# A graph network's batch loop on one core: rows in order of position, the next layer norm moved, the last gates cut in halves

**Trace summary.** One profiled execution on the slowest core, in us unless ns is written; L12 is line 12 of the kernel. 1 busy time (PEld: TensorE's weight loads), 2 busy tenths in 40 slices (PEclk: granted clock), 3 DMA queues, 4 the chain that ended last, 5 costly groups with the idle time before them and its releaser, 6 DMA issues.

```text
span 2518.4 us, 54950 instructions
## 1 busy us (share of the span) xinstructions
PE 2104.4 (84%) x21584; PEld 1354.7 (54%) x21584; DVE 1639.3 (65%) x3549; ACT 1070.6 (43%) x1819; POOL 685.4 (27%) x606
## 2 busy tenths in 40 slices
PE   6968888888888888988888888888879788888897
PEld 5756464545646455564645456464545645455563
DVE  4357757584775758576575847757485775758574
ACT  2456334343534435353344435334343533435342
POOL 1005141322414133241413224141332413133240
PEclk7889999999999999999999999999999999999998
DMA  6422021110302011030201103021110302111020
GB/s 213 125 80 69 9 85 35 55 56 19 102 9 89 30 53 60 18 102 16 83 30 58 53 19 102 9 85 34 51 61 18 102 9 86 35 51 60 17 69 34
DMA packets 81720, 144.35 MB, mean 57 GB/s; under 512 B 9241, under 2 KB 26009, under 8 KB 81434
## 3 DMA queue, kind: packets, MB, share of 16 engines
q1 hardware_dynamic: 77931, 137.72, 17.5%
q10 hardware_dynamic: 3504, 2.79, 0.5%
HBM read 118.78 MB, written 21.70 MB: 56 GB/s over the span
## 4 chain that ended last, share of the span: by engine, by line
PE 35%; issue 25%; DVE 22%; POOL 13%; ACT 3%; DMA 1%; SPq 0%; DVEq 0%; POOLq 0%; ACTq 0%
PE ps L1692 25%; POOL a_lo L1061 10%; DVE spectrum L1391 4%; PE ps L1738 3%; DVE h_lo L1250 2%; POOL spectrum L1047 2%; DVE E L1537 2%; DVE a_hi L1348 2%; DVE c2f L1515 1%; PE ps L1756 1%; DVE a_hi L1342 1%; DVE work L1391 1%; DVE spectrum L1356 1%; DVE spectrum L1388 1%; DVE LT L1537 1%
## 5 line engine op out<-in xcount | busy, mean ns | idle before, releaser
L1061 POOL TENSOR_TENSOR a_lo<-E,a_hi 128x512 f16<-128x512 f32 x256 | 331.3, 1297 | 454.0 <-ACT a_hi L1140 454.0
L1833 PE MATMUL ps<-spectrum,wf_hi 128*128 128x65 f16 x7936 | 410.2, 195 | 47.1 <-DVE work L1388 46.2
L1833 PEld LDWEIGHTS ps<-spectrum,wf_hi 128*128 128x128 f16 x7936 | 392.9, 98 | 69.9 <-DVE work L1388 53.1
L1833 PE MATMUL ps<-spectrum,wf_lo 128*128 128x65 f16 x3968 | 395.4, 195 | 0.0
L1833 PEld LDWEIGHTS ps<-spectrum,wf_lo 128*128 128x128 f16 x3968 | 367.4, 98 | 26.1 <-issue 1.0
L1067 POOL TENSOR_TENSOR a_hi<-h_hi,a_lo 128x512 f32<-128x512 f16 x64 | 73.2, 1164 | 1005.6 <-ACT a_lo L1206 1005.6
L1131 ACT ACTIVATE E<-ps,nsq 128x512 f32<-128x512 f32 x256 | 174.1, 687 | 324.6 <-POOL a_lo L1061 264.9
L1377 DVE SCALAR_TENSOR_TENSOR E<-E,adj 128x512 f32<-128x512 f32 x256 | 176.3, 694 | 161.4 <-ACT E L1131 158.5
L1820 PE MATMUL ps<-a_hi,m_hi 128*128 128x512 f16 x512 | 202.0, 394 | 36.8 <-DVE xc L1388 36.8
L1820 PE MATMUL ps<-a_lo,m_hi 128*128 128x512 f16 x512 | 200.7, 392 | 0.0
L1820 PE MATMUL ps<-a_hi,m_lo 128*128 128x512 f16 x512 | 200.1, 391 | 0.0
(11 more groups left out here) (220 smaller groups left out, 4539.3 us busy)
## 6 DMA issues: line engine op xcount, KB each, us to landing
adj<-in_adj_t SPq DMA_DIRECT2D x256, 256.0 KB, 2.6
xrow<-in_x SPq DMA_DIRECT2D x16, 512.0 KB
tr<-in_x SPq DMA_DIRECT2D x32, 256.0 KB, 2.7
out<-c2f SPq DMA_DIRECT2D x32, 256.0 KB, 2.3
out<-tr SPq DMA_DIRECT2D x32, 256.0 KB, 2.9
xrow<-in_x SPq DMA_DIRECT2D x16, 484.0 KB
c2f<-in_x SPq DMA_DIRECT2D x32, 242.0 KB
w_raw<-in_weights SPq DMA_DIRECT2D x34, 128.0 KB, 3.5
```

Of the source, the lines that this page charges most:

```text
L1061: nc.gpsimd.tensor_tensor(a_lo[:, j % T], E[:, j % 2], a_hi[:, j % T], ALU.subtract).then_inc(pool_alo, 1)
L1833: ins = nc.tensor.matmul(dst, wt[:, w, m * P:(m + 1) * P], data[:, v, 0:WINDOWS], start=(n == 0), stop=(n == count - 1))
```

**Old kernel.**

| what | value |
|---|---|
| time, median of 3 (lowest to highest) | 2522.23 us (2518.84 to 2525.44) |
| profiled execution: time / span | 2520.17 us / 2518.4 us |
| TensorE busy / granted clock | 2104.4 us (84%) / 0.94 |
| VectorE busy | 1639.3 us (65%) |
| ScalarE busy | 1070.6 us (43%) |
| GpSimd busy | 685.4 us (27%) |
| chain that ended last | PE 35%, issue 25%, DVE 22%, POOL 13% |
| gate matmul 128x512, L1692 (xc, w_hi), mean | 379 ns (they overlap) |
| VectorE operation 128x512 f32 in order, L1321, mean | 688 ns |

**Computes.**

```python
h = relu(layernorm(x))
# _L1_gnn_ref(h, adj, ...):
a = relu(bn(conv1d(h, conv1_w, 0)))            # 1x1
a = bn(conv1d(a, conv2_w, 8))                  # 17 taps along the rows
x_conv = relu(a + h)
s = h @ w_se.T + b_se                          # 3 columns
A = exp(-dist(s, s)) * adj                     # 1024 x 1024
x_nmp = A @ relu(h @ w_msg.T + b_msg)
gi = concat(x_conv, x_nmp) @ w_ih.T + b_ih
gh = h @ w_hh.T + b_hh
r = sigmoid(gi_r + gh_r); z = sigmoid(gi_z + gh_z)
n = tanh(gi_n + r * gh_n)
out = x + (1 - z) * n + z * h
```

**Patch.**

- Rows stand in order of position: row 128 t + p of x is in partition p, tile t. h_hi, h_lo, n_hi and n_lo are written without a step, the output's transposes read without one, and the gates read n through a stepped view (`in_order`).
- The layer norm of the next batch (statistics, scale, transposes, hidden) leaves the products and the inverse transform; it now stands beside the first gates (m = 0) and the first half of the last gates.
- The last gates (m = 1) run half by half, with banks of their own: first half, transposes of the next batch, second half's hn and r, conv1, its z and in, messages; then the windows.
- E has 4 buffers in place of 2, and passing follows the products three steps behind in place of two.
- The negated sines' high part is copied by ScalarE from PSUM; GpSimd makes only the low part, in three pieces. The stacks' transposes and the distances use 24 rows in place of 128.

```diff
+E_RING = 4
-sp.dma_start(xrow[:, FOUR:2 * FOUR, :], x[b, HALF:N, :].rearrange("(p r) d -> p r d", r=FOUR))
+sp.dma_start(xrow[:, 1:T, :], x[b, P:N, :].rearrange("(t p) d -> p t d", p=P))
-def by_rest(row, h):
-    return row.rearrange("p (n r) -> p r n", r=FOUR)[:, 2 * h:2 * h + 2, :]
+def in_order(row, h):
+    return row.rearrange("p (r n) -> p n r", r=FOUR)[:, h * P:(h + 1) * P, :]
...
 # ScalarE
+nc.scalar.activation(XN_hi[...window j...], ps[:, BANK_DFT[j % 4], ...][:, :, sine(1):REAL], ACT.Copy, scale=-1.0)
-wait(act, pool_alo, PIECES * b + j - 1)
-nc.scalar.activation(E[:, j % 2], ps[:, BANK_DIST[j % 2], :], ACT.Exp, ...)
+wait(act, pool_alo, PIECES * b + j + 1 - E_RING)
+nc.scalar.activation(E[:, j % E_RING], ps[:, BANK_DIST[j % 2], :], ACT.Exp, ...)
-nc.scalar.activation(by_rest(n_hi[d], h), ps[:, BANK_NMP[h][d], :]..., ACT.Copy, scale=1.0 / ASCALE)
+nc.scalar.activation(n_hi[d][:, h * HALF:(h + 1) * HALF], ps[:, BANK_NMP[h][d], :], ACT.Copy, scale=1.0 / ASCALE)
...
 # VectorE, order of one batch
-window_low(b, 0..3) with gate_low, gate_mix, gate_result of (b - 1, 1) between; window_low(b, 4..8)
+window_low(b, 0..8)
 add_rows(b - 1)
 weigh(0); weigh(1)
-norm_stats(b + 1, range(4))
 weigh(2); unit(0)
-norm_stats(b + 1, range(4, T))
 weigh(3); weigh(4); unit(1)
-norm_sums(b + 1)
...
-norm_shift(b + 1)
...
 nmp_low(0)
-hidden(b + 1, 1 - p, 0)
 turned_even(); even_results()
-hidden(b + 1, 1 - p, 1)
 results()
+nmp_low(1)
 scaled(0); shifted(0, 0); shifted(0, 1)
-nmp_low(1)
 scaled(1)
...
+norm_stats(b + 1, range(T))
+gate_reset(b, 0, h); norm_sums(b + 1); gate_candidate(b, 0, h); norm_shift(b + 1)
+gate_low, gate_mix, gate_result of (0, 0) and (0, 1)
+gate_reset(b, 1, 0); gate_candidate(b, 1, 0); hidden(b + 1, 1 - p, 0); hidden(b + 1, 1 - p, 1)
+gate_low, gate_mix, gate_result of (1, 0); gate_reset(b, 1, 1)
+conv1_sum and conv1_low of b + 1; gate_candidate(b, 1, 1)
+message(b + 1, 0..7) with gate_low, gate_mix, gate_result of (1, 1) between; embedding(b + 1)
 # TensorE
-if 2 <= s < 2 + T: passing(s - 2)
+if 3 <= s < 3 + T: passing(s - 3)
 passing(T + t)
-if not last and t == 2: transposed(b + 1, 0)
-if not last and t == 4: transposed(b + 1, 1)
...
-from_n = [operand(OFF_IH, C + k, n_hi[k], n_lo[k]) for k in range(C)]
+from_n = [ordered(OFF_IH, C + k, n_hi[k], n_lo[k]) for k in range(C)]    # v = in_order(n, h)
...
-conv1(b + 1, 1 - p)
-messages(b + 1, 1 - p)
-gate(BANK_HN, ...); gate(BANK_R, ...); gate(BANK_Z, ...); gate(BANK_IN, ...)    # m = 1, both halves
+for which in ("hn", "r", "z", "in"): second(0, which)
+transposed(b + 1, 0); transposed(b + 1, 1)
+second(1, "hn"); second(1, "r")
+conv1(b + 1, 1 - p)
+second(1, "z"); second(1, "in")
+messages(b + 1, 1 - p)
```

More of the change, by code:

```diff
@@ L31 @@
 PAIRS = [(0, 0), (0, 1), (1, 0), (1, 1), (0, 2), (2, 0)]
+STACK = 4 * len(PAIRS)
 TAPS = 17
@@ L824, in build @@
         nsq = sb("nsq", [P, T])
-        RS = sb("RS", [P, T, P], BF16)
-        LS = sb("LS", [P, T, P], BF16)
+        RS = sb("RS", [P, T, STACK], BF16)
+        LS = sb("LS", [P, T, STACK], BF16)
         RT = sb("RT", [P, N], BF16)
         LT = sb("LT", [P, N], BF16)
-        E = sb("E", [P, 2, HALF])
+        E = sb("E", [P, E_RING, HALF])
         a_hi = sb("a_hi", [P, T, HALF], F16)
@@ L927, in build @@
         stored = [sem(f"out_stored{i}") for i in range(4)]
-        BANK_CONV1 = (6, 7, 2, 3)
+        BANK_CONV1 = (4, 5, 0, 1)
         BANK_MSG = (4, 5, 0, 1)
-        BANK_DFT = (2, 3, 6, 7)
+        BANK_DFT = (6, 7, 2, 3)
         BANK_STACK = (4, 5)
@@ L1039, in minus @@
             def minus(b):
[L1041 to L1048, removed]
+                for lo, hi in MINUS:
+                    pool.wait_ge(x_done, CHUNKS * b + hi)
+                    cut = slice(IN_CHUNK * lo, min(IN_CHUNK * hi, WINDOWS))
+                    n = cut.stop - cut.start
+                    for c in range(C):
+                        f = c * REAL + sine(1)
+                        nc.gpsimd.tensor_tensor(XN_lo[:, c * SINES:(c + 1) * SINES, cut], X_lo[:, f:f + SINES, cut],
+                                                minus_one[:].unsqueeze(2).to_broadcast([P, SINES, n]), ALU.mult).then_inc(pool_minus, 1)
             def message_low(b):
@@ L1060, in body @@
                     pool.wait_ge(act_ahi, PIECES * b + j + 1)
-                    nc.gpsimd.tensor_tensor(a_lo[:, j % T], E[:, j % 2], a_hi[:, j % T], ALU.subtract).then_inc(pool_alo, 1)
-                    if j == 5 and not last:
-                        norm(b + 1)
+                    nc.gpsimd.tensor_tensor(a_lo[:, j % T], E[:, j % E_RING], a_hi[:, j % T], ALU.subtract).then_inc(pool_alo, 1)
+                if not last:
+                    norm(b + 1)
                 for m in range(C):
@@ L1068, in body @@
                                                 cand[:, h], ALU.subtract).then_inc(pool_d, 1)
-                    if m == 0 and not last:
-                        message_low(b + 1)
+                if not last:
+                    message_low(b + 1)
             nc.gpsimd.memset(minus_one[:], -1.0).then_inc(minus_set, 1)
@@ L1170, in nmp, with hidden_gate, reset_gate, update_gate @@
                             act.wait_ge(pool_alo, PIECES * (b + 1))
-                        nc.scalar.activation(by_rest(n_hi[d], h), ps[:, BANK_NMP[h][d], :].rearrange("p (r n) -> p r n", r=2), ACT.Copy,
+                        nc.scalar.activation(n_hi[d][:, h * HALF:(h + 1) * HALF], ps[:, BANK_NMP[h][d], :], ACT.Copy,
                                              scale=1.0 / ASCALE).then_inc(act_nmp, 1)
+                def hidden_gate(m, h):
+                    i = 4 * b + 2 * m + h
+                    act.wait_ge(pe_hn, i + 1)
+                    if m == 1:
+                        act.wait_ge(g_res, i - 1)
+                    nc.scalar.activation(cand[:, h], ps[:, BANK_HN[m][h], :], ACT.Identity, bias=gate_b[:, 4 + m:5 + m],
+                                         scale=0.5 / WSCALE).then_inc(act_hn, 1)
+                def reset_gate(m, h):
+                    i = 4 * b + 2 * m + h
+                    act.wait_ge(pe_r, i + 1)
+                    if m == 1:
+                        act.wait_ge(g_rh, i - 1)
+                    nc.scalar.activation(tr[:, h], ps[:, BANK_R[m][h], :], ACT.Tanh, bias=gate_b[:, m:m + 1],
+                                         scale=0.5 / WSCALE).then_inc(act_r, 1)
+                def update_gate(m, h):
+                    i = 4 * b + 2 * m + h
+                    act.wait_ge(pe_z, i + 1)
+                    if m == 1:
+                        act.wait_ge(g_mix, i - 1)
+                    nc.scalar.activation(tz[:, h], ps[:, BANK_Z[m][h], :], ACT.Tanh, bias=gate_b[:, 2 + m:3 + m],
+                                         scale=0.5 / WSCALE).then_inc(act_z, 1)
+                def candidate(m, h):
+                    act.wait_ge(g_cand, 4 * b + 2 * m + h + 1)
+                    nc.scalar.activation(cand[:, h], cand[:, h], ACT.Tanh, bias=cols[:, 20 + m:21 + m]).then_inc(act_cand, 1)
                 nmp(0)
-                if not last:
-                    hidden(b + 1, 1 - p, 0)
-                    hidden(b + 1, 1 - p, 1)
                 nmp(1)
+                hidden_gate(0, 0)
+                hidden_gate(0, 1)
                 for m in range(C):
@@ L1182, in body @@
                         nc.scalar.activation(xc_hi[:, m, r * HALF:(r + 1) * HALF], (c2f, tr)[m][:, r], ACT.Relu).then_inc(act_xc, 1)
[L1184 to L1209, removed]
@@ new lines, in body @@
+                reset_gate(0, 0)
+                reset_gate(0, 1)
+                update_gate(0, 0)
+                update_gate(0, 1)
+                if not last:
+                    for t in range(4):
+                        normalised(b + 1, t)
+                candidate(0, 0)
+                candidate(0, 1)
+                if not last:
+                    for t in range(4, T):
+                        normalised(b + 1, t)
+                hidden_gate(1, 0)
+                reset_gate(1, 0)
@@ L1211, in _ @@
+                update_gate(1, 0)
+                candidate(1, 0)
+                if not last:
+                    hidden(b + 1, 1 - p, 0)
+                    hidden(b + 1, 1 - p, 1)
+                hidden_gate(1, 1)
+                reset_gate(1, 1)
+                if not last:
+                    conv1_high(b + 1)
+                update_gate(1, 1)
+                candidate(1, 1)
+                if not last:
+                    message(b + 1)
             for t in range(T):
@@ L1249, in hidden @@
                     dve.wait_ge(act_h, 4 * b + 2 * c + h + 1)
-                    nc.vector.scalar_tensor_tensor(by_rest(h_lo[:, p, c], h), ps[:, BANK_H[2 * c + h], :].rearrange("p (r n) -> p r n", r=2),
-                                                   0.0, by_rest(h_hi[:, p, c], h), ALU.max, ALU.subtract).then_inc(h_done, 1)
+                    cut = slice(h * HALF, (h + 1) * HALF)
```

(223 more changed lines are left out.)

111 lines of the change are left out of this document (39 added, 72 removed).

**After the run.** New time over old: 1.2158, so slower.

| | before | after |
|---|---|---|
| time, median (lowest to highest) | 2520.72 us (2518.84 to 2525.44) | 3065.09 us (3057.2 to 3075.15) |
| ratio, 95% interval | | 1.2158 [1.2117, 1.2199] |
| profiled span | 2518.4 us | 3073.3 us |
| TensorE busy | 2104.4 us (84%) | 2940.6 us (96%) |
| mean granted clock | 0.94 | 0.84 |

A forecast was written before the change was run, and what follows sets the result against it. TensorE's 124.91 us of work in a 148.70 us batch was the bound, leaving 23.8 us to win. Gains of 3.5, 2, 3 and 6 us, less 0.5, made 14 us a batch, 210 us in all: 2312 us, range 2255 to 2440 us.

The forecast's parts named there:

- the stepped stream: 72 gate matmuls a batch streaming n with a step: if double cost, 250 us more, ending near 2565 us; chance one in six.
- The sum of the gains: All forecast gains together: 14 us a batch, 210 us over 15 or so batches.
- The bound: TensorE's 124.91 us of work a batch: no matmul goes away, so the period cannot fall much below 125 us.
- The wait for exponentials: TensorE's 3.0 us a batch waiting for exponentials, which have two buffers; four E buffers were to win 2 us.
- that for the transform behind the statistics: TensorE's 3.8 us wait in the products; moving the statistics behind the inverse transform was to win about 3.5 us.
- that for h_lo: TensorE's 3.9 us wait a batch; four h_lo were to leave the VectorE chain, within a tail gain of 6 us.
- VectorE's wait for x: VectorE sat 8.4 us on the next batch's x before freeing the products' banks.
- an h_lo: VectorE operation in the tail: two take 2.28 us where a contiguous operation takes 0.69 us.

**Why the prediction was wrong.**

The main cause of the measured 544 us loss is the gates' read of n (the kernel's name for the reference's x_nmp) as the moving operand of TensorE, through a view in which neighbouring columns lie 512 bytes apart (every fourth jumps back). Such a matmul of 512 columns takes 0.863 us where a plain one takes 0.217 us. There are 72 in a batch: 72 x 16 x 0.646 us = 744 us. With n written in the gates' order and read without the step, and the rest of the change kept, the kernel took 2209.3 us where it took 3065.09 us with it: 856 us. With the step put alone into the kernel before, it took 3355.54 us where that took 2519.22 us: 836 us. The rest of the change wins 310 us, so that 856 us of cost leave a loss of 546 us, against 544 us measured.

- **The step that failed: the price and the chance of the stepped stream.** The forecast sum had no term for it. The prediction named it as the strongest way to the slower side, but put it at double (15.7 us a batch, ending near 2565 us) because VectorE's writes with a step of 8 bytes nearly double, and gave it one chance in six. It is four times (0.863 against 0.217 us, 46.5 us a batch). The analogy took the price of a step of 8 bytes for jumps of 512: read with a step of 8 bytes, n does cost double (0.45 us each, 2464.57 us in all). No row of the kernel before showed a moving operand with a step, and the prediction said so; a price that nothing bounds should have widened the range and the chance. The nearest rows were of TensorE's weight loads, and the prediction did not use them: the output's transposes load f32 data with a step of 16 bytes, 213 ns a load, where those of x load without one, 146 ns; written in order after the change, the same loads take 145 ns. They show that a step costs TensorE too, though not how much for the moving operand.
- **A second cost behind it, not foreseen.** While TensorE streams the jumping view its granted clock falls from 1.0 to 0.50, though it is busy all the time, and the plain matmuls that follow take 0.42 us instead of 0.217 us. The xc gate matmuls with the high weights went from a mean of 379 to 514 ns. TensorE's busy time over the whole run is 2940.6 us with the stepped read and 2050.5 us without it, 890 us more. The stream itself is 744 us of that. The other 146 us, 9 us a batch, are plain matmuls that took longer, about 125 us of it those of xc (summed from start to start on the two timelines). Idle time that is 23 us lower gives a little back (the two profiled spans differ by 867.5 us). No run has the jumps without the lower clock; with a step of 8 bytes the clock stays up (0.973), and there the stream, 72 x 16 x 0.233 us = 268 us, is nearly all of the 289 us over the kernel that reads n as it is stored (2464.57 against 2175.77 us).
- **The sum of the gains: right in kind, too small.** The forecast was 14 us a batch and 210 us in all. With n written by the step and read without one, the rest of the change gave 2519.22 - 2209.3 = 310 us (ratio 0.8775 [0.8746, 0.8804]). TensorE's idle time in a batch fell by 18 us (23.8 to 5.8). The other 4.2 us of the batch are work that got shorter as the clock rose from 0.94 to 0.99 (a gate matmul of h_hi with the high weights went from a mean of 414 to 379 ns), which the sum did not have.
- **The terms of the gain.** The wait for exponentials (3.0 us), that for the transform behind the statistics (3.8 us) and that for h_lo (3.9 us) are gone from the changed kernel's batch, with the stepped read and without it. So are three that the sum did not name, 6.5 us together: TensorE's waits for the messages' rows (2.5 us), for the inverse transform before a passing (2.3 us) and for n_lo (1.7 us). VectorE's wait for x fell from 112.9 to 1.8 us over the whole run, and an h_lo from 1321 to 684 ns. What each part of the change is worth alone was not tried.
- **The bound.** "The period cannot fall much below 125 us" held: with n read without the step a batch took 126.52 us (with the step, 181.84 us). Its ground was less firm: TensorE's own work fell from 124.91 to 120.72 us with the clock.

TensorE's weight loads (PEld) in the kernel before, of the output's transposes and of x's,

```profile
L1719 PEld LDWEIGHTS ps<-eye,a_hi 128*128 128x128 f32 x256 | 37.6, 213 | 15.2 <-DVE a_hi L1348 8.2 <-ACT LT L1125 6.8
L1705 PEld LDWEIGHTS ps<-eye,xrow 128*128 128x128 f32 x256 | 31.4, 146 | 18.8 <-issue 13.0
```

show the step of 16 bytes and its absence. The busy times of the changed kernel with n written by the step and read without one begin

```profile
PE 2050.5 (93%) x21584; PEld 1326.8 (60%) x21584; DVE 1630.1 (74%) x3549; ACT 1062.1 (48%) x1963; POOL 622.0 (28%) x574
```

against PE 2940.6 us for the same x21584 with the stepped read.

VectorE's groups by line and shape in the kernel before,

```profile
L1250 DVE SCALAR_TENSOR_TENSOR h_lo<-ps,h_hi 128x512 f16<-128x512 f32 x64 | 78.0, 1321 | 6.7 <-ACT h_hi L1095 6.7
...
L1226 DVE BATCH_NORM_STATS2 stats<-xrow 128x6 f32<-128x256 f32 x128 | 44.7, 411 | 112.9 <-DMA xrow<-xnew 112.9
```

and in the one after show the last two numbers of the terms:

```profile
L1258 DVE BATCH_NORM_STATS2 stats<-xrow 128x6 f32<-128x256 f32 x128 | 43.3, 411 | 1.8 <-DMA xrow<-xnew 1.8
...
L1283 DVE SCALAR_TENSOR_TENSOR h_lo<-ps,h_hi 128x512 f16<-128x512 f32 x64 | 40.0, 684 | 24.6 <-ACT h_hi L1097 24.6
```

**What to carry to other kernels.**

Where data has to be reordered, pay for it once where it is written, not in the operand that TensorE streams 72 times a batch: eight stepped n writes a batch cost this kernel 33 us in all (2209.3 us against 2175.77 us with the reordering left out), the stepped read 856 us. When a change brings an access pattern that no row of the profile prices, measure that pattern alone first, or give it a wide range; a price from another engine with a smaller step is no bound. And a busy share that rises to 96% beside a longer time, with the same number of instructions, says that instructions got longer: compare means of the same shape before looking for waits.

**What the runs showed of the hardware.**

- A moving f16 operand of 512 columns took, in one kernel with nothing but the step changed, 0.217 us without a step, 0.23 us at 4 bytes, 0.45 us at 8 bytes, 0.90 us at 16 bytes and 0.863 us with jumps of 512 bytes. Worked out, that is about 1.7 ns for each 16 bytes touched (0.863 us / 512 = 1.69 ns; 0.45 us / 256 = 1.76 ns; 0.90 us / 512 = 1.76 ns), nearly hidden when four columns lie in 16 bytes.
- TensorE's weight loads of 128x128 f32 took 213 ns with a step of 16 bytes in the kernel before and 145 ns without one in the kernel after.
- The Trainium skill's page "SBUF — State Buffer" (section "Door 1: The DMA port swizzle") says that accesses which cross to a new 16-byte line pay a penalty, and that a step of up to 8 bf16 is free. The runs agree on the 16 bytes; on the free step they differ for TensorE's moving operand of f16, as wide as bf16: a step of 4 elements already cost double and one of 8 four times; one of 2 cost 0.23 us against 0.217 us. The measurement decides.
- TensorE's granted clock fell although the profile counts the engine as busy throughout: at 100% busy with jumping streams it fell to 0.50 (1.2 GHz), and at 100% busy with plain ones it was 1.00. With the step of 8 bytes the mean stayed at 0.973, with 16 bytes it was 0.836. The stepped matmuls themselves took 0.86 us at either level.
